# Cross-attention and FFN on one core: three PSUM banks for batch 0's maxima, a new order of SP's transfers, a shift on ScalarE's queue, weights converted in four pieces

## The chip, the core and the metric

The kernel runs on one core of a Trainium2 chip. The metric is device time in microseconds (us) of one execution; smaller is better. TensorE (PE) multiplies, VectorE (DVE), ScalarE (ACT) and GpSimd (POOL) work on tiles, SyncE (SP) only issues transfers. A weight load of TensorE has a row of its own in the profile (PEld), and a transfer issued by an engine's queue is marked SPq or ACTq.

## The reference, cut to what matters

Eight batches of 256 tokens with 128 features, 16 heads of 8 features. x and the context are float32, the mask is all true in these inputs.

```python
x = x + xattn(layernorm(x), ctx, ctx, mask, w_q, w_k, w_v, w_o)
x = x + ffn(layernorm(x), w_gate, w_up, w_down)

def xattn(query, key, value, mask, w_q, w_k, w_v, w_o):
    Q, K, V = heads(query @ w_q.T), heads(key @ w_k.T), heads(value @ w_v.T)
    scores = jnp.where(mask, einsum('bhtd,bhsd->bhts', Q, K) / np.sqrt(DK), -jnp.inf)
    out = einsum('bhts,bhsd->bhtd', softmax(scores), V)
    return merge(out) @ w_o.T

def ffn(x, w_gate, w_up, w_down):          # int32 weights, scaled by 1/127, 384 hidden
    return (silu(x @ wg.T) * (x @ wu.T)) @ wd.T
```

## The kernel before, in words

**Data.** K and Q of a batch are projected as float32 with heads and tokens, split into three bfloat16 parts (main, rest, rest of the rest) whose six products make the scores at nearly float32's accuracy. The parts are written to DRAM (`to_dram`, L201) and read back in another layout (`from_dram`, L180): 48 rows of products for each of 16 heads, plus a row for the mask (`spread_mask`, L193) and two rows for the shift, the negative maximum of each score row (`spread_shift`, L215, 8 KB). Even batches lie in rows 0 to 63 of `q_ops` and `k_ops`, odd ones in rows 64 to 127, so a score matmul takes half of the array's rows. Batches 0 and 1 share buffer 0, batches 2 and 3 buffer 1. Each buffer is first filled with ones: buffer 0 by GpSimd (L1250) and VectorE, buffer 1 by ScalarE (`fill_ones`, L757).

**Two passes over the scores.** The softmax needs each row's maximum before the exponential. So for each head the scores are made once without the shift into a `max_bank` (`max_scores`, L314; two banks, 512 columns), and VectorE reduces them (`head_max`, L907, line L909); a later pass makes them again with the shift as rows of the product (`scores`, L302, into a `score_bank`), ScalarE takes the exponential (`exp`, L665, line L670), and TensorE multiplies with V (`times_v`, L366). The maxima of eight heads are split into two bfloat16 parts (`parts_of_max`, on VectorE L912 for batch 0, on GpSimd L1215 for the others), turned by TensorE (`turn_max`, L358), copied by ScalarE (`copy_max_t`, L673) and sent to the rows of the shift.

**Order of work.** Every engine runs one instruction stream, written out by hand, and waits on semaphores. After a start in which batches 0 and 1 are projected, TensorE runs a prologue (L495 to L515): for k in 0 to 15 `max_head(0, k)`, with the projections of batches 2 and 3, the turns of normalised x and of batch 0's maxima, and dummy matmuls (`keep_warm`, L466, 128 rows, 128 columns) between. A score matmul for head k waits until the head two before it is reduced (`max_done`). Then come stages b = 0 to 6, in which `both(b, k)` (L459) interleaves batch b's shifted scores with batch b+1's scores for the maxima; between these pairs of heads stand all other steps: V products, turns, projections, the FFN of batch b-2. The last stage has batch 7's scores alone. The texts call b = 0 the first stage, b = 1 the second, b = 2 the third.

ScalarE's order in the prologue is L792 to L801: it places V of batch 1, fills `k_ops` 1, copies turned x of batch 2, places V of batch 2, fills `q_ops` 1, copies K and Q of batch 2, turned x and then K and Q of batch 3, V of batch 3, and the turned maxima. In the second stage it converts the FFN weights from int32 in three pieces of 384 columns (`convert_weights`, L762, called at L838, L856, L865). GpSimd (L1243 to L1295) makes constants, zeroes V's six buffers (`fill_v`), splits K and Q (`split_kq`, L1199: 1.2 + 0.6 + 1.2 us), and in each stage splits maxima; in the second stage it does the root and shift of batch 7 (L1276, L1277) ahead of `parts_of_max(2, 0)`.

SP's order (L225 to L298) is one queue: loads, batch 0's writes, batch 0's reads in three groups of heads (0 to 3, 4 to 7, 8 to 15: `heads_from_dram`, L187), batch 1's writes (L247 to L252), batch 1's reads with the mask, the first shift (L259), the load of x for batches 4 to 7, batch 2's writes, and so on.

## Time and profile before

| what | value |
| --- | --- |
| runs shown | 173.84, 175.05, 181.29 us; median 175.05 |
| the profiled execution's own time | 174.08 us |
| its span, first to last instruction | 172.3 us |
| busy over the span | PE 155.0 us (90%), DVE 132.5 (77%), ACT 114.9 (67%), POOL 57.7 (33%) |
| granted TensorE clock, mean | 0.990 of full speed |
| transfers | 17.05 MB, 99 GB/s over the span |

The rows below come from one profiled execution. In a timeline a row has the start, the length of the stretch of like instructions, the engine, the line, the operation, what it writes and reads with their forms, the count, and in brackets how long the engine was idle ahead of it and what ended that. A matmul's length there runs from its issue to its modelled end, so consecutive matmuls overlap. The profile cannot name a transfer as the end of a wait; it then says "issue".

### The profile page before, as it was taken

What the parts mean: (1) busy time and instruction counts of PE and PEld (TensorE: products, weight loads), DVE (VectorE), ACT (ScalarE), POOL (GpSimd) and SP (SyncE); (2) the same over time, 40 slices, a digit from 0 to 9 for tenths busy, and PEclk for the clock granted to TensorE, in tenths of its full rate; (3) what the DMA queues carried; (4) which work ended last, traced back from release to release, by engine and by line L of the source; (5) the groups of instructions that cost most, each with busy time, mean ns of one, the idle gap of its engine ahead of it and who ended that gap; (6) DMA issues with size and microseconds to landing.
All of it is one profiled execution on the core that took longest, in us unless ns stands there. A gap on an engine that the chain in (4) does not pass through costs nothing.

```text
span 172.3 us, 4175 instructions
## 1 busy us (share of the span) xinstructions
PE 155.0 (90%) x1556; PEld 96.4 (56%) x1556; DVE 132.5 (77%) x317; ACT 114.9 (67%) x244; POOL 57.7 (33%) x108
## 2 busy tenths in 40 slices
PE   5977989999987899999999999999899979999693
PEld 5755545455545355555655565555565547646592
DVE  5686887997695958987899789789978952714763
ACT  3366643798997997777857676776678756675130
POOL 8658595233771595060014003200600060100100
PEclk9999996999999999999999999999999999999999
DMA  5669689969399149906400820291000001000011
GB/s 160 192 193 194 177 130 266 253 116 248 98 156 315 51 89 147 316 8 129 63 2 6 169 51 2 32 154 36 0 6 0 32 0 58 10 4 0 0 63 30
DMA packets 17796, 17.05 MB, mean 99 GB/s; under 512 B 1584, under 2 KB 16176, under 8 KB 17104
## 3 DMA queue, kind: packets, MB, share of 16 engines
q1 hardware_dynamic: 17440, 16.51, 41.5%
q8 instruction: 12, 0.20, 0.5%
q10 hardware_dynamic: 336, 0.27, 0.5%
q14 instruction: 8, 0.07, 0.1%
HBM read 9.24 MB, written 7.34 MB: 96 GB/s over the span
## 4 chain that ended last, share of the span: by engine, by line
PE 35%; issue 23%; DVE 20%; POOL 15%; ACT 5%; POOLq 0%; ACTq 0%
DVE neg_max L909 11%; PE score_bank L309 6%; POOL xn L1232 5%; PE pv_bank L468 5%; PE prep_bank L445 3%; PE max_bank L327 3%; POOL rstd L1225 3%; PE ffn_bank L341 2%; PE pv_bank L375 2%; ACT probs L670 2%; PE ffn_bank L345 2%; POOL max_parts L1220 1%; PE post_bank L396 1%; PE prep_bank L362 1%; POOL rstd L1173 1%
## 5 line engine op out<-in xcount | busy, mean ns | idle before, releaser
L909 DVE TENSOR_REDUCE neg_max<-max_bank 128x2 f32<-128x512 f32 x128 | 82.2, 685 | 16.8 <-PE max_bank L327 16.7
L670 ACT ACTIVATE probs<-score_bank 128x512 f32<-128x512 f32 x128 | 69.6, 596 | 13.8 <-PE score_bank L309 13.7
L327 PE MATMUL max_bank<-k_ops,q_ops 49*128 49x256 bf16 x256 | 43.6, 277 | 1.8 <-DVE neg_max L909 0.9
L309 PE MATMUL score_bank<-q_ops,k_ops 51*128 51x256 bf16 x256 | 42.2, 276 | 1.5 <-ACT probs L670 1.1
L375 PE MATMUL pv_bank<-probs,v_ops 128*32 128x256 f32 x480 | 32.2, 385 | 0.0
L309 PEld LDWEIGHTS score_bank<-q_ops,k_ops 51*128 51x128 bf16 x256 | 18.9, 95 | 21.6 <-ACT probs L670 10.4
L1225 POOL TENSOR_TENSOR rstd<-var,minus_half 128x2 f32<-128x2 f32 x8 | 5.7, 708 | 58.8 <-DVE var L1006 58.8
L327 PEld LDWEIGHTS max_bank<-k_ops,q_ops 49*128 49x128 bf16 x256 | 16.8, 95 | 7.3 <-DVE neg_max L909 5.0
L375 PEld LDWEIGHTS pv_bank<-probs,v_ops 128*32 128x32 f32 x480 | 12.7, 109 | 11.1 <-issue 6.1
L755 ACT ACTIVATE tanh<-ffn_bank 128x256 f32<-128x256 f32 x17 | 6.5, 383 | 12.3 <-PE ffn_bank L435 12.3
L468 PE MATMUL pv_bank<-ident_bf 128*128 128x128 bf16 x124 | 12.0, 253 | 1.9 <-POOL ident_bf L1248 1.9
L468 PEld LDWEIGHTS pv_bank<-ident_bf 128*128 128x128 bf16 x124 | 9.5, 116 | 4.6 <-issue 2.5
L1218 POOL CAST max_parts<-neg_max 128x16 bf16<-128x16 f32 x14 | 2.8, 196 | 25.7 <-DVE neg_max L909 25.7
L432 PE MATMUL ffn_bank<-xn_t,wff 128*128 128x256 f32 x36 | 10.9, 384 | 0.0
L445 PE MATMUL prep_bank<-wff,hidden 128*128 128x128 f32 x60 | 9.2, 290 | 1.6 <-DVE hidden L1014 1.6
L435 PE MATMUL ffn_bank<-xn_t,wff 128*128 128x256 f32 x34 | 10.1, 379 | 0.0
L1232 POOL TENSOR_SCALAR xn<-x,moments,rstd 128x128 f32<-128x128 f32 x12 | 9.5, 794 | 0.6
L445 PEld LDWEIGHTS prep_bank<-wff,hidden 128*128 128x128 f32 x60 | 7.5, 191 | 3.5 <-DVE hidden L1014 1.8
L1173 POOL TENSOR_TENSOR rstd<-var,minus_half 128x2 f32<-128x2 f32 x8 | 5.7, 715 | 10.4 <-DVE var L934 10.3
L1207 POOL TENSOR_TENSOR kq_rest<-kq_f,kq_parts 128x512 f32<-128x512 f32 x6 | 6.9, 1157 | 3.8 <-ACT kq_parts L732 3.8
L677 ACT ACTIVATE max_t<-prep_bank 16x256 bf16<-16x256 bf16 x16 | 5.9, 369 | 2.8 <-PE prep_bank L362 2.5
L1011 DVE SCALAR_TENSOR_TENSOR gated<-tanh,ffn_bank 128x256 f32<-128x256 f32 x17 | 7.0, 413 | 1.0 <-ACT tanh L755 1.0
(145 smaller groups left out, 225.3 us busy)
## 6 DMA issues: line engine op xcount, KB each, us to landing
k_ops<-k_rows SPq DMA_DIRECT2D x7, 384.0 KB, 4.5
q_ops<-q_rows SPq DMA_DIRECT2D x7, 384.0 KB, 6.2
k_rows<-kq_parts SPq DMA_DIRECT2D x8, 192.0 KB, 4.3
q_rows<-kq_parts SPq DMA_DIRECT2D x8, 192.0 KB, 3.5
k_rows<-kq_parts SPq DMA_DIRECT2D x8, 128.0 KB, 4.1
q_rows<-kq_parts SPq DMA_DIRECT2D x8, 128.0 KB, 3.4
out<-x_all SPq DMA_DIRECT2D x7, 128.0 KB, 1.9
wff_int<-w_ff SPq DMA_DIRECT2D x1, 576.0 KB, 4.3
```

What stands on the lines that cost most here:

```text
L309: mm = pe.matmul(score_bank[k % 2][:, t * S:(t + 1) * S], rows(k_ops, b, ROWS)[:, k, t * P:(t + 1) * P], rows(q_ops, b, ROWS)[:, k, :], st ...
L327: mm = pe.matmul(max_bank[k % 2][:, t * S:(t + 1) * S], rows(q_ops, b, MAX_ROWS)[:, k, t * P:(t + 1) * P], rows(k_ops, b, MAX_ROWS)[:, k, ...
L375: mm = pe.matmul(to[VCOLS * lane:VCOLS * (lane + 1), g * S:(g + 1) * S], v_ops[b % V_RING][:, t, LANES * g + lane, s], probs[:, (LANES * q ...
L432: return pe.matmul(to[:, 0:S], wff[:, 2 * c], xn2_t[:, :], start=True, stop=True)
L435: pe.matmul(to[:, S:2 * S], wff[:, 2 * c + 1], xn2_t[:, :], start=True, stop=True).then_inc(gate_up, 1)
L445: mm = pe.matmul(to[:, t * P:(t + 1) * P], hidden[:, b % 2, c, t * P:(t + 1) * P], wff[:, 2 * CH + c], start=c == 0, stop=c == CH - 1)
L468: pe.matmul(to[:, 0:P], ident_bf[:, :], ident_bf[:, :], start=True, stop=True)
L670: act.activation(probs[:, k % RING].rearrange("p t s -> p (t s)"), score_bank[k % 2][:, :], ACT.Exp, scale=SCALE).then_inc(probs_ready, 1)
L909: dve.tensor_reduce(neg_max[:, b % 2, :, k], max_bank[k % 2][:, :].rearrange("p (t s) -> p t s", t=TT), AX.X, ALU.max, negate=True).then_i ...
L1173: pool.tensor_tensor(rstd1[:, TT * b:TT * (b + 1)], var1[:, TT * b:TT * (b + 1)], minus_half[:, TT * b:TT * (b + 1)], ALU.pow).then_inc(rs ...
L1225: pool.tensor_tensor(rstd2[:, :], var2[:, :], minus_half[:, 0:TT], ALU.pow).then_inc(rstd2_done, 1)
L1232: ins = pool.tensor_scalar(xn2[:, t], x1[:, b, t], moments2[:, t, 0:1], rstd2[:, t:t + 1], ALU.subtract, ALU.mult)
```

## The change

It has these parts. (1) Batch 0's scores for the maxima go round three banks: `max_bank` 0, `max_bank` 1 and `score_bank` 0 (`bank_of_max`), so for batch 0 head k waits for the reduce of head k-3 instead of k-2; batch 1's first two heads wait until all 16 are reduced. The projections of V for batches 2 and 3 go to `post_bank` and stand at other heads. (2) The dummy matmuls of the prologue use rows 64 to 127 only (`keep_warm_beside`), six or two after each head and ten at the end, where 32 full ones stood. (3) On SP batch 1's K writes and the first Q write stand ahead of the reads of batch 0's heads 8 to 15; the waits for buffer 1's fills move behind. (4) The first shift is issued on ScalarE's queue; buffer 1's K half is filled by GpSimd ahead of the split of batch 3, its Q half by ScalarE behind the first shift. (5) The weights are converted in four pieces of 256, 256, 256 and 384 columns, the first in the second stage and three in the third, and TensorE waits for each piece where the first FFN uses it. (6) On GpSimd root and shift of batch 7 stand behind the first split of batch 2's maxima, and zeroings of V's buffers 4 and 5 move into the first stage.

The diff, cut to its core:

```diff
@@ SP
             heads_from_dram(sp, 0, 1)
-            heads_from_dram(sp, 1, 2)
-            heads_from_dram(sp, 0, 2)
             for part, done in enumerate((k_part1, k_part2, k1_part3)):
                 sp.wait_ge(done, 1 if part == 2 else 2)
                 to_dram(1, 1, part)
-            for part, done in enumerate((q_part1, q_part2, q1_part3)):
-                sp.wait_ge(done, 1 if part == 2 else 2)
-                to_dram(1, 0, part)
-            sp.wait_ge(k_filled[1], 1)
+            sp.wait_ge(q_part1, 2)
+            to_dram(1, 0, 0)
+            heads_from_dram(sp, 1, 2)
+            heads_from_dram(sp, 0, 2)
+            sp.wait_ge(q_part2, 2)
+            to_dram(1, 0, 1)
+            sp.wait_ge(q1_part3, 1)
+            to_dram(1, 0, 2)
             from_dram(sp, 1, 1)
             sp.wait_ge(mask_ready, 1)
             spread_mask(sp, 1)
-            sp.wait_ge(q_filled[1], 1)
             from_dram(sp, 1, 0)
-            spread_shift(0, 0)
+            sp.wait_ge(max_t_ready, 1)
             sp.dma_start(x_all[:, 4:B], x[:, 4:B]).then_inc(x_in[3], 16)
...
+                if b == 0:
+                    sp.wait_ge(k_filled[1], 1)
+                    sp.wait_ge(q_filled[1], 1)
                 if b + 2 < B:
                     from_dram(sp, b + 2, 1)
@@ TensorE
+        def bank_of_max(b, k):
+            return (max_bank[0], max_bank[1], score_bank[0])[k % 3] if b == 0 else max_bank[k % 2]
...
-                    if n >= 2:
-                        pe.wait_ge(max_done, n - 1)
+                    if b == 0 and k >= 3:
+                        pe.wait_ge(max_done, k - 2)
+                    elif b > 0:
+                        pe.wait_ge(max_done, HEADS if n == HEADS else n - 1)
...
+            def keep_warm_beside(n, to):
+                for _ in range(n):
+                    pe.matmul(to[:, 0:P], ident_bf[HALF_ROWS:P, :], ident_bf[HALF_ROWS:P, :], start=True, stop=True)
...
             for k in range(HEADS):
                 max_head(0, k)
-                if k in (0, 3, 4, 6, 11, 13, 14, 15):
-                    keep_warm(4, pv_bank)
+                keep_warm_beside(6 if k in (0, 6, 7, 11, 12, 13, 14, 15) else 2, pv_bank)
                 if k == 1:
                     pe.wait_ge(v_ready, 2)
-                    project_v(2, score_bank[0])
+                if k == 4:
+                    project_v(2, post_bank)
                 if k == 2:
+                    pe.wait_ge(xn1_t_ready, 3)
                     pe.wait_ge(q_rest, 1)
                     project_kq(2)
                 if k == 5:
                     turn_xn1(3, prep_bank)
-                if k == 7:
+                if k == 9:
                     pe.wait_ge(part1_done, 1)
                     project_kq(3)
                 if k == 8:
-                    pe.wait_ge(q_rest, 2)
-                    project_v(3, score_bank[1])
+                    pe.wait_ge(v_ready, 3)
+                    project_v(3, post_bank)
                 if k == 10:
                     turn_max(0, 0, prep_bank)
+            pe.wait_ge(q_rest, 2)
             pe.wait_ge(v_ready, 4)
+            keep_warm_beside(10, pv_bank)
+            pe.wait_ge(max_done, HEADS - 1)
@@ ScalarE
             place_v(1, score_bank[0])
-            fill_ones(k_ops, k_filled)
             copy_xn1_t(2, post_bank)
-            place_v(2, score_bank[0])
-            fill_ones(q_ops, q_filled)
             copy_kq(2)
+            place_v(2, post_bank)
             copy_xn1_t(3, prep_bank)
+            place_v(3, post_bank)
             copy_kq(3)
-            place_v(3, score_bank[1])
             copy_max_t(0, 0, prep_bank)
+            spread_shift(act, 0, 0)
+            act.activation(q_ops[1][:, :, :].rearrange("p h s -> p (h s)").bitcast(F32),
+                           ident[:, 0:1].broadcast_to([P, HEADS * S // 2]), ACT.Copy, bias=ONES_PAIR, scale=0.0)\
+                .then_inc(q_filled[1], 1)
...
+                lo, hi = (2 * c, 2 * c + 2) if c < CH else (2 * CH, 3 * CH)
+                act.activation(wff[:, lo:hi], wff_int[:, lo:hi], ACT.Copy).then_inc(wff_ready, 1)
...
                 exp(b, 5)
+                if b == 2:
+                    convert_weights(1)
...
                 exp(b, 9)
-                if b == 1:
-                    convert_weights(0)
+                if b == 2:
+                    convert_weights(2)
...
                 exp(b, 13)
                 if b == 1:
-                    convert_weights(1)
+                    convert_weights(0)
+                if b == 2:
+                    convert_weights(3)
...
                     copy_xn1_t(7, prep_bank)
-                    convert_weights(2)
@@ GpSimd
             split_kq(2)
-            fill_v(4)
+            fill_k(1)
             split_kq(3)
-            fill_v(5)
 
             for b in range(LAST):
                 if b == 0:
+                    fill_v(4)
                     root_of_x(4)
                     shift_of_x(4)
+                    fill_v(5)
                 if b == 1:
                     split_kq(5)
-                    root_of_x(7)
-                    shift_of_x(7)
                 if b == 2:
                     split_kq(7)
                 parts_of_max(b + 1, 0)
+                if b == 1:
+                    root_of_x(7)
+                    shift_of_x(7)
```

## Rows read from the trace of the kernel before

**Rows 1.** Busy time by stretch: length, PE, PEld, DVE, ACT, POOL, clock, DMA, GB/s.

```profile
14.84:27.33 12.49, 11.97 (x84) 6.37 (x85) 10.40 (x18) 5.37 (x10) 10.02 (x14) 0.98 0.79 166
...
90.60:106.60 16.00, 15.14 (x170) 9.15 (x168) 14.24 (x32) 11.61 (x24) 3.06 (x8) 1.00 0.31 61
```

**Rows 2.** Waits in the prologue: us in total, times, longest.

```profile
DVE neg_max L909 <- PE max_bank L327: 2.6, 4, 1.0
```

**Rows 3.** Timeline of VectorE, prologue: start, length; in brackets idle before.

```profile
15.25 1.34 DVE L909 TENSOR_REDUCE neg_max<-max_bank 128x2 f32<-128x512 f32 x2 [0.99 <-PE max_bank L327]
...
18.25 3.33 DVE L909 TENSOR_REDUCE neg_max<-max_bank 128x2 f32<-128x512 f32 x5 [0.69 <-PE max_bank L327]
...
23.23 4.37 DVE L909 TENSOR_REDUCE neg_max<-max_bank 128x2 f32<-128x512 f32 x7
...
28.01 1.29 DVE L909 TENSOR_REDUCE neg_max<-max_bank 128x2 f32<-128x512 f32 x2
```

**Rows 4.** Chain that ended last, TensorE's pieces in the prologue.

```profile
15.86 0.64 PE score_bank L354 x4
...
16.83 0.63 PE ffn_bank L341 x2
...
17.89 0.32 PE max_bank L327 x2
...
18.21 0.33 PE pv_bank L468 x4
```

**Rows 5.** Timeline of TensorE: two bare heads, later a pair of scores.

```profile
22.81 0.61 PE L327 MATMUL max_bank<-k_ops,q_ops 49*128 49x256 bf16 x4
...
50.12 0.28 PE L309 MATMUL score_bank<-q_ops,k_ops 51*128 51x256 bf16 x1
...
50.13 0.28 PE L327 MATMUL max_bank<-k_ops,q_ops 49*128 49x256 bf16 x1
```

**Rows 6.** Timeline of ScalarE, prologue.

```profile
16.82 1.90 ACT L758 ACTIVATE q_ops<-ident 128x2048 f32<-128x2048 f32 x1
...
22.44 0.59 ACT L732 ACTIVATE kq_parts<-ffn_bank 128x512 bf16<-128x512 f32 x1
...
23.66 0.37 ACT L677 ACTIVATE max_t<-prep_bank 16x256 bf16<-16x256 bf16 x1 [0.35 <-PE prep_bank L362]
```

**Rows 7.** DMA issues: KB, median us to landing; last the tile q_ops, 0 to 50 us.

```profile
q_ops<-q_rows SPq DMA_DIRECT2D x1, 192.0 KB, 4.4
...
k_ops<-mask_bias SPq DMA_DIRECT2D x7, 8.0 KB, 5.1
...
k_ops<-mask_bias ACTq DMA_DIRECT2D x1, 8.0 KB, 2.0
...
DMA to landing us min/median/max: 3.0/5.2/7.2
```

**Rows 8.** Timeline of SP's queue.

```profile
13.44 1.56 SPq L207 DMA_DIRECT2D k_rows<-kq_parts  x3
...
20.67 0.51 SPq L185 DMA_DIRECT2D q_ops<-q_rows  x1
```

**Rows 9.** Busy time of TensorE by stretch with its clock; a reduce of VectorE's timeline.

```profile
27.60:28.00 0.40, 0.40 (x8) 0.50 0.88 239
...
30.25 1.29 DVE L909 TENSOR_REDUCE neg_max<-max_bank 128x2 f32<-128x512 f32 x2 [0.96 <-PE max_bank L327]
```

**Rows 10.** Timeline, second stage: GpSimd's work and TensorE's wait for it.

```profile
48.92 1.16 POOL L1212 TENSOR_TENSOR kq_parts<-kq_rest,kq_parts 128x512 bf16<-128x512 f32 x1
...
52.17 0.20 POOL L1218 CAST max_parts<-neg_max 128x16 bf16<-128x16 f32 x1
...
52.82 0.27 PE L362 MATMUL prep_bank<-ident_bf,max_parts 128*16 128x128 bf16 x2 [1.08 <-POOL max_parts L1220]
```

**Rows 11.** A conversion in ScalarE's timeline; ScalarE's waits in the third stage.

```profile
57.42 0.53 ACT L764 ACTIVATE wff<-wff_int 128x384 f32<-128x384 int32 x1
...
ACT tanh L755 <- PE ffn_bank L435: 1.6, 3, 0.6
```

More of the change, by code:

```diff
@@ L191, in heads_from_dram, with spread_shift @@
                           dram[0].ap()[:, S * lo:S * hi]).then_inc(landed[g], 16)
+        def spread_shift(eng, b, g):
+            first = HALF_ROWS * (b % 2) + SHIFT_ROW
+            eng.wait_ge(max_t_ready, 2 * b + g + 1)
+            eng.dma_start(q_ops[(b // 2) % 2][first:first + 2, HALF * g:HALF * (g + 1)], max_t[g][:, :])\
+                .then_inc(shift_spread[b][g], 16)
         def spread_mask(eng, b):
@@ L213, in all_to_dram @@
                     to_dram(b, side, part)
-            def spread_shift(b, g):
-                first = HALF_ROWS * (b % 2) + SHIFT_ROW
-                sp.wait_ge(max_t_ready, 2 * b + g + 1)
-                sp.dma_start(q_ops[(b // 2) % 2][first:first + 2, HALF * g:HALF * (g + 1)], max_t[g][:, :])\
-                    .then_inc(shift_spread[b][g], 16)
             def store(b):
@@ L272, in _ @@
                 if b == 0:
-                    spread_shift(1, 0)
+                    spread_shift(sp, 1, 0)
                     all_to_dram(3, 1)
@@ L281, in _ @@
                     all_to_dram(5, 0)
-                    spread_shift(2, 0)
+                    spread_shift(sp, 2, 0)
                 elif b == 2:
@@ L287, in _ @@
                     all_to_dram(7, 0)
-                    spread_shift(3, 0)
+                    spread_shift(sp, 3, 0)
                 elif b + 1 < B:
-                    spread_shift(b + 1, 0)
+                    spread_shift(sp, b + 1, 0)
                 if b >= 4:
@@ L326, in max_scores @@
                         pe.wait_ge(k_spread[b], 32)
-                mm = pe.matmul(max_bank[k % 2][:, t * S:(t + 1) * S],
+                mm = pe.matmul(bank_of_max(b, k)[:, t * S:(t + 1) * S],
                                rows(q_ops, b, MAX_ROWS)[:, k, t * P:(t + 1) * P],
@@ L431, in project_gate @@
                 pe.wait_ge(xn2_t_ready, b + 1)
+                if b == 0 and c:
+                    pe.wait_ge(wff_ready, c + 1)
                 return pe.matmul(to[:, 0:S], wff[:, 2 * c], xn2_t[:, :], start=True, stop=True)
@@ L443, in project_down @@
                     pe.wait_ge(hidden_done, CH * (b + 1))
+                    if b == 0:
+                        pe.wait_ge(wff_ready, CH + 1)
                 for c in range(CH):
@@ L562, in _ @@
                     if b == 2:
-                        pe.wait_ge(wff_ready, CH)
+                        pe.wait_ge(wff_ready, 1)
                         pe.wait_ge(part1_done, 6)
@@ L755, in gate_tanh @@
                 act.activation(tanh[:, n % 2], of[:, 0:S], ACT.Tanh, scale=0.5 * WEIGHT_SCALE).then_inc(tanh_ready, 1)
-            def fill_ones(ops, filled):
-                act.activation(ops[1][:, :, :].rearrange("p h s -> p (h s)").bitcast(F32),
-                               ident[:, 0:1].broadcast_to([P, HEADS * S // 2]), ACT.Copy, bias=ONES_PAIR, scale=0.0)\
-                    .then_inc(filled[1], 1)
             def convert_weights(c):
+                lo, hi = (2 * c, 2 * c + 2) if c < CH else (2 * CH, 3 * CH)
                 act.wait_ge(wff_loaded, 16)
-                act.activation(wff[:, CH * c:CH * (c + 1)], wff_int[:, CH * c:CH * (c + 1)], ACT.Copy)\
-                    .then_inc(wff_ready, 1)
+                act.activation(wff[:, lo:hi], wff_int[:, lo:hi], ACT.Copy).then_inc(wff_ready, 1)
             def last_gate_tanh(c, of):
@@ L1234, in normalise_x1, with fill_k @@
                 ins.then_inc(xn2_done, 1)
+            def fill_k(i):
+                pool.memset(k_ops[i][:, :, :].rearrange("p h s -> p (h s)").bitcast(F32), ONES_PAIR)\
+                    .then_inc(k_filled[i], 1)
             def fill_v(i):
@@ L1249, in _ @@
                                    pattern=[[-1, P]], channel_multiplier=1).then_inc(ident_ready, 1)
[L1250 to L1251 removed]
+            fill_k(0)
             pool.wait_ge(consts_ready, 1)
```

6 lines of the change are left out of this document (2 added, 4 removed).

## The prediction

> **What bounds the kernel now.** I read the busy time by stretch first. Batch 0 is handled in a prologue (14.84 to 27.33 us) in which TensorE makes the 16 heads' scores for the maxima and VectorE reduces them; then come eight stages, one a batch. From the fourth stage on a stage is 16.00 us with TensorE busy for 15.14 of it [rows 1], and no edit reaches these stages. What can move lies ahead of 75 us.
>
> In the prologue VectorE is busy 10.40 of 12.49 us [rows 1], and the waits there show that it waited four times for TensorE, 2.6 us in all [rows 2]. 0.99 us of that is before the first head; the other 1.6 us is between heads [rows 3]. With two banks TensorE can be two heads ahead; when a projection stands between two heads VectorE runs dry. The chain that ended last runs through TensorE there [rows 4]. The second stage has a wait of another kind, on GpSimd, which I come to below.
>
> The profiled execution took 174.08 us (span 172.3, 1.78 around it). The runs shown are 173.84, 175.05 and 181.29; leaving out the last as a disturbed one, the two others' middle is 174.45, 0.37 above the profiled execution. I make the sum against 174.08 and add 0.37 at the end.
>
> **Three banks and warmers on the other half of the array.** TensorE's new order, priced from rows: a head between half-array work takes 0.215 us (four matmuls start 0.11 apart, [rows 5]); next to work that fills the array it takes 0.32 [rows 4], so a change between the two costs about 0.11. V's projection takes 0.64, K and Q together 0.63 + 0.43 = 1.06, four warmers 0.33 with their change, so 0.055 each [rows 4]. The new warmers use rows 64 to 127, as the second of the pairs of scores does later, and such pairs start 0.01 us apart [rows 5]; so I count six of them as 0.32 beside the head's second matmul, a head with six as 0.43, with two as 0.215. A turn I take as 0.32, like a head with its change.
>
> From 14.84, when the first reads have landed, TensorE ends head 0 at 15.27, 1 at 15.48, 2 with the projection at 16.86, 3 at 17.08, 4 with V at 18.04, 5 with a turn at 18.68, 6 at 19.11, 7 at 19.54, 8 with V at 20.50, 9 with K and Q at 21.88, and it starts head 10 at 21.88. A head's result is there 0.41 us after its first matmul (15.25 after 14.84, [rows 3]). VectorE reduces a head in 4.37/7 = 0.62 us where it never waits, 3.33/5 = 0.67 in another stretch [rows 3]. Head 10 can be reduced from 22.29, and the six left take 3.7 to 4.0 us: the end is at 26.0 to 26.3, where it is 23.23 + 4.37 = 27.60 now. TensorE's first head of batch 1 waits for that last reduce (max_done 16) and its two matmuls follow: result at about 26.7, against 28.01 [rows 3]. **Gain 1.3 us.** Bounds: 1.5 with the faster reduce; if the warmers don't run beside the heads, each head costs its 0.055 times two or six more, below.
>
> What hides the rest: ScalarE loses one 1.90 us fill to GpSimd, and the other [rows 6] moves behind the first shift. K and Q of batch 3 are projected by 21.9; their two copies, 0.59 us the second and the first as long, end about 1.15 us later, the copy of the maxima takes 0.37 [rows 6], so the shift is issued at 23.5, its issue takes 0.65 or so, and the fill ends at 26.1. The first exponential can't start before 26.6. That cover is 0.5 us; beyond it every delay of ScalarE is a delay of the first stage. On GpSimd the fill of 1.8 us (it filled the other buffer in 1.80) stands ahead of batch 3's split and takes the place of a zeroing of V; what waits for that split is a write that SP issues 10 us later.
>
> **SP's order.** Batch 1's writes start at 12.5 instead of 13.44, ahead of the reads of batch 0's heads 8 to 15, and those move from 12.5 and 13.0 to about 14.6 and 15.1 behind four writes. With the 4.4 us that this read needed to land [rows 7] they are there at 19.5, and TensorE wants head 8 at 19.54, VectorE its result at 20.5. So the slack is 0 to 0.5 us and I charge nothing; with the tile's longest landing, 7.2 us [rows 7], it is 22.3. Batch 1's last read is issued at 20.67 now and had landed by 27.34, when batch 1's first head ran: at most 6.7 us [rows 8]. Its writes are now all issued a little sooner, so I expect it issued at 20 and landed by 26.3; a charge of 0 to 0.4, and I take 0. No wait on it shows now, so this part alone gains nothing: it keeps the shorter prologue from running into a transfer.
>
> **The first shift on ScalarE's queue.** Issued at 23.5, it must land by 26.2. A transfer of the same 8 KB landed 2.0 us after its issue on ScalarE's queue and, at the median of seven, 5.1 us on SP's [rows 7]. The nearest row is ScalarE's: 25.5, in time. With 5.1 it is 28.6, and the first stage starts 2.3 us later than worked out. The Trainium skill, DMA: Bandwidth & Descriptors, section "Issuing engines are not separate DMA queues", says that transfers of all issuing engines run on the same 16 DMA engines and that a second issuer saves only issue time; by that the 5.1 us would hold. So far these rows speak against it, though they come from different moments.
>
> **The clock.** From about 27 to 30 us the granted clock is 0.50, the 1.2 GHz level [rows 9]; before it fell TensorE had been waiting between heads, for a few tenths of a microsecond each time, since about 23. In it VectorE waits 0.96 us for the third head of batch 1 [rows 9]. If the denser warmers keep 2.4 GHz, that wait goes, nearly all; if not, nothing does. No row tells which; both ends are 0 and 0.96, and I take the middle, **0.5 us**.
>
> **Second stage: GpSimd's order.** Batch 2's first half of the maxima is split on GpSimd only at 52.17, behind batch 7's root and shift. TensorE has stood 1.08 us for it when it goes on at 52.82 [rows 10], so it was free at 51.74. The split now comes first; GpSimd is done with batch 5 at 48.92 + 1.16 = 50.08 [rows 10], and the eighth maximum is there too by then, so the parts are ready at about 50.6, before TensorE asks. **Gain 1.05 us**; root and shift come out when they do now, since the variance is what they wait for. Late next are the two exponentials ahead of this turn, and they are done by 51.7, so I take nearly all of it; the lower end is 0.6, if ScalarE, which hardly rests in this stage, binds later in it.
>
> **Weights in four pieces.** Three conversions of 384 columns take 0.53 to 0.56 us each in the second stage [rows 11]. After the change one of 256 (0.4, scaled) is left there and 0.4 + 0.4 + 0.55 = 1.35 us moves to the third. There ScalarE waits 1.6 us for gates before three of its tanh [rows 11], each behind one of the moved pieces or shortly after, and that absorbs most of it. I charge **0.1**; the ends are a gain of 0.7 (two pieces less in the second stage let it run ahead) and a loss of 0.7 (half of what moves stays uncovered). TensorE's added waits for a piece come one pair of heads or more after it.
>
> **Sum:** 1.3 + 0.5 + 1.05 - 0.1 = 2.75 us; 174.08 - 2.75 = 171.33, and with 0.37 **171.7 us**.
>
> **Rivals.**
> (A) The clock stays at 2.4 GHz all through: 1.4 + 0.96 + 1.05 = 3.4, 171.0 us. For it: more warmers, and no change of array use between them and the heads. Against it: they fill only half the array.
> (B) The shift lands late, as on SP's queue: minus 2.3, so 174.0 us, no change to be measured. The rule cited above is this case. For it: SP's bulk writes of batch 2 start at the same moment. Against it: the 2.0 us row.
> (C) The warmers cost their time in the line: a head with two or six of them takes 0.11 us more than counted, ten times ahead of head 10, so about 1.0 of the prologue's 1.3 goes: 172.7 us. Against it: the pairs 0.01 us apart; for it: no row has these warmers.
> (D) On the slower side: batch 0's later heads land late. It decides from 20.05 on, when VectorE would run dry at head 8. At 7.2 us they land at 22.3 and head 8 is reduced 2.2 us late; everything on TensorE behind it moves too, and the pause brings the low clock (another 0.96 at most): 1.3 - 2.2 - 0.96 + 1.05 - 0.1 = -0.9, so 175.4 us. Against it: 4.4 us with the same bytes in the queues.
> (E) The change doesn't do what it says: VectorE is no sooner at the end since the projections, not the banks, hold TensorE back. In part it is so, and the sum has it: without them 16 heads would take 16 x 0.62 = 9.9 us from 15.25, and end at 25.2, not 26.2.
>
> **How the numbers follow.** Forecast 0.50, A 0.20, B 0.08, C 0.12, D 0.05, other small shortfalls 0.05. Two per cent of the time is 3.5 us, about what a measurement of this kernel can tell from no change. Forecast, B, C and most of D lie within it; A is at its edge, and half of it and some of the forecast's upper spread make 0.25 for faster; slower by over 2% needs D with more than I priced, 0.04. The range runs from 170.2 (A with the better ends, 3.4 + 0.8) to 173.7 (nearly B).
>
> **What would show it.** Right: VectorE's first reduce of batch 1 at 26.4 to 27.0 and no gap over 0.3 us between heads 1 and 9; the wait of TensorE on GpSimd's parts at about 50 us gone; the first exponential at 26.6 to 27.0; third stage no longer than now (15.9). Wrong: a pause of TensorE at head 8 (D); a pause of 1 us or more ahead of the first scores with VectorE already done (B); TensorE never idle in the prologue and the end later than 26.6 (C). The clock's row from 26 to 31 us decides between the forecast and A.

## The result, and the profile after

| what | before | after |
| --- | --- | --- |
| median of 20 runs each | 174.51 us | 173.56 us |
| ratio after/before, 95% interval | | 0.9926 [0.9900, 0.9952] |
| the profiled execution's own time | 174.08 us | 172.40 us |
| its span | 172.3 us | 170.6 us |

The ratio is 1.3 us of 174.5. The forecast was 2.75 us (ratio 0.984): the sign came out, and a little under half of the size did. The ratio leaves out the runs that took over 1.5% longer than the fastest of their kernel (four of 20 before, five of 20 after), the medians do not. The profiled execution of after is 1.2 us under its kernel's median, so the traces below tell where time goes, and the ratios how much it is over all runs.

The first place to look is the start of each stage. These are the starts of the first exponential of stages one to four in ScalarE's timeline, before and after, with the difference:

```
stage     before    after    gained up to here
first     27.97     27.69    0.28
second    43.20     42.65    0.55
third     59.73     57.53    2.20
fourth    75.05     73.37    1.68
```

Up to the second stage I had worked out 1.8 us (prologue and clock) and 0.55 came. Over the second and third stage I had worked out 0.95 (1.05 - 0.1), and 1.13 came. So the miss lies ahead of the second stage. Timeline of the prologue's end after the change, all engines:

```profile
23.51 0.36 SPq L265 DMA_DIRECT2D x_all<-x  x1
23.52 0.77 ACTq L199 DMA_DIRECT2D q_ops<-max_t  x1
23.91 1.91 SPq L216 DMA_DIRECT2D k_rows<-kq_parts  x3
...
24.56 0.94 PE L486 MATMUL pv_bank<-ident_bf 64*128 64x128 bf16 x14
...
25.48 0.68 DVE L931 TENSOR_REDUCE neg_max<-max_bank 128x2 f32<-128x512 f32 x1
...
27.24 0.27 PE L317 MATMUL score_bank<-q_ops,k_ops 51*128 51x256 bf16 x1 [1.74 <-DMA q_ops<-max_t]
...
27.78 1.29 DVE L931 TENSOR_REDUCE neg_max<-max_bank 128x2 f32<-128x512 f32 x2 [1.15 <-PE max_bank L337]
```

VectorE's last reduce of batch 0 ends at 25.48 + 0.68 = 26.16; it was 27.60 [rows 3]. That is the shorter prologue as worked out. But TensorE has been standing since 25.50, and goes on at 27.24 only: the first shifted scores wait 1.74 us for the shift that ScalarE's queue issued at 23.52. (So the profile can name a transfer as the end of a wait: here the bracket does.) The first reduce of batch 1 is at 27.78, against 28.01 [rows 3]. The chain of work that ended last has the transfer as its own piece:

```profile
23.52 3.59 DMA q_ops<-max_t
```

Busy time by stretch (columns as in [rows 1], the clock third from the end):

```profile
14.84:26.30 11.46, 10.25 (x129) 7.02 (x126) 10.59 (x19) 5.48 (x10) 10.77 (x12) 1.00 0.87 192
26.30:28.40 2.10, 1.16 (x15) 0.83 (x16) 0.91 (x4) 0.71 (x2) 1.12 (x3) 0.98 1.08 320
28.40:31.80 3.40, 3.40 (x32) 1.95 (x29) 2.84 (x10) 2.03 (x5) 0.00 (x0) 0.51 0.56 131
31.80:41.00 9.20, 8.93 (x109) 4.83 (x108) 8.71 (x22) 8.40 (x19) 4.69 (x12) 1.00 0.90 191
```

VectorE works 10.59 of 11.46 us in the prologue. Then comes the pause, and behind it 3.4 us at a granted clock of 0.51, which is the 1.2 GHz level. Before, the low stretch lay at 27 to 30 us [rows 9]; it has moved and has not gone. The second stage and the third, timeline:

```profile
49.50 0.20 POOL L1240 CAST max_parts<-neg_max 128x16 bf16<-128x16 f32 x1
...
51.01 0.28 PE L372 MATMUL prep_bank<-ident_bf,max_parts 128*16 128x128 bf16 x2
...
55.74 0.43 ACT L782 ACTIVATE wff<-wff_int 128x256 f32<-128x256 int32 x1
...
70.35 0.52 ACT L782 ACTIVATE wff<-wff_int 128x384 f32<-128x384 int32 x1
```

The split of batch 2's maxima starts at 49.50 where it started at 52.17, and the turn has no bracket, so TensorE waits for nothing; before it waited 1.08 us there [rows 10]. A piece of 256 columns of the weights takes 0.43 us, one of 384 takes 0.52.

### The profile page after: what moved, and what is told of

It is laid out like the page before. It is cut to its first block, busy times and chain, and to the rows that moved or that the text cites. A ratio compares the mean times of both kernels' runs of the same rounds, so it can differ in the third digit from the quotient of the medians.

```text
span 170.6 us, 4259 instructions
## 1 busy us (share of the span) xinstructions
PE 153.5 (90%) x1598; PEld 98.0 (57%) x1598; DVE 132.6 (78%) x317; ACT 113.5 (67%) x244; POOL 59.4 (35%) x109
## 4 chain that ended last, share of the span: by engine, by line
PE 36%; issue 23%; DVE 17%; POOL 13%; ACT 7%; DMA 2%; POOLq 0%; ACTq 0%
DVE neg_max L931 9%; PE score_bank L317 7%; POOL xn L1254 6%; PE pv_bank L482 4%; PE pv_bank L385 4%; PE prep_bank L459 3%; POOL rstd L1247 3%; ACT probs L692 2%; DMA q_ops<-max_t 2%; PE ffn_bank L351 1%; PE post_bank L406 1%; PE ffn_bank L355 1%; ACT kq_parts L754 1%; POOL max_parts L1242 1%; PE max_bank L337 1%
## 5 line engine op out<-in xcount | busy, mean ns | idle before, releaser
L931 DVE TENSOR_REDUCE neg_max<-max_bank 128x2 f32<-128x512 f32 x123 | 79.1, 685 | 14.6 <-PE max_bank L337 14.5
L337 PE MATMUL max_bank<-k_ops,q_ops 49*128 49x256 bf16 x246 | 41.2, 277 | 0.6
L482 PE MATMUL pv_bank<-ident_bf 128*128 128x128 bf16 x92 | 9.1, 269 | 1.9 <-POOL ident_bf L1274 1.9
L482 PEld LDWEIGHTS pv_bank<-ident_bf 128*128 128x128 bf16 x92 | 7.9, 123 | 3.0 <-POOL ident_bf L1274 1.9
L1036 DVE TENSOR_TENSOR hidden<-ffn_bank,gated 128x256 f32<-128x256 f32 x17 | 7.2, 424 | 0.6
```

Source lines behind the costliest of these rows:

```text
L337: mm = pe.matmul(bank_of_max(b, k)[:, t * S:(t + 1) * S], rows(q_ops, b, MAX_ROWS)[:, k, t * P:(t + 1) * P], rows(k_ops, b, MAX_ROWS)[:, k ...
L482: pe.matmul(to[:, 0:P], ident_bf[:, :], ident_bf[:, :], start=True, stop=True)
L931: dve.tensor_reduce(neg_max[:, b % 2, :, k], bank_of_max(b, k)[:, :].rearrange("p (t s) -> p t s", t=TT), AX.X, ALU.max, negate=True).then ...
L1036: dve.tensor_tensor(hidden[:, b % 2, c], of[:, S:2 * S], gated[:, n % 2], ALU.mult).then_inc(hidden_done, 1)
```

## The experiments

All times stand beside runs of the kernel before on the same chip. "us of the ratio" below is a difference of two ratios by 174.5. Each kernel has 4 to 12 runs, and its interval is 0.3 to 0.6% to either side. Against the change (0.9900 to 0.9952) the intervals of four kernels lie clear of it: the shift left out, the shift on SP's queue alone, that with 24 warmers, and that with three pieces of weights. Against the kernel with the shift on SP's queue (0.9785 to 0.9889) SP's old order and the full warmers are clear of it. The other differences touch or overlap, and are as good as the trace beside them.

**What the shift's wait costs.** Leave the first shift out (heads 0 to 7 of batch 0 are then made without their maxima subtracted):

```diff
-                    if k % HALF == 0:
+                    if k % HALF == 0 and (b or k):
                         pe.wait_ge(shift_spread[b][k // HALF], 16)
...
-                if b:
+                if b and (b > 1 or g):
                     act.wait_ge(shift_spread[b - 1][g], 16)
...
-            spread_shift(act, 0, 0)
```

> The changed kernel without the first shift: heads 0 to 7 of batch 0 take their exponential without the maxima subtracted (that transfer and the wait for it are left out). This prices the wait. Theory: the first scores start with the last reduce, 26.2 us, the first exponential at 26.6, VectorE's first reduce of batch 1 at 26.7; time 1.0 to 1.2 us under the changed kernel, more (up to 1.8) if the low clock from 28 to 32 us goes too. Rival (something else is due at 27.2, batch 1's last read for example): no change.

Measured: 170.19 us, ratio 0.9792 [0.9744, 0.9839]; that is 2.3 us of the ratio under the changed kernel. The first exponential is at 26.22, and the clock is 1.00 throughout. So the wait, with the clock behind it, is worth more than the 1.45 us that were missing.

**Is it the queue, or what runs beside it?** First the shift on SP's queue, ahead of the load of x:

```diff
             from_dram(sp, 1, 0)
-            sp.wait_ge(max_t_ready, 1)
+            spread_shift(sp, 0, 0)
             sp.dma_start(x_all[:, 4:B], x[:, 4:B]).then_inc(x_in[3], 16)
...
-            spread_shift(act, 0, 0)
```

> The changed kernel with its first shift issued on SP's queue, just ahead of the load of x, as in the kernel before. Theory (the shift's landing sets the start of the first stage, and what slows it is SP's bulk that is issued at the same moment, 23.5 us): on SP the shift is ahead of that bulk in one queue and lands sooner, within 3 us; TensorE's wait before the first scores shrinks from 1.74 to 1.2 us or less, the time falls by 0.3 to 0.6 us against the changed kernel. Rival (ScalarE's queue is the faster one, and without it the landing is as late as the mask's on SP, 5.1 us): the wait grows to 3 us and the time rises by about 1 us. Rival (a small transfer takes about 3.6 us from either queue): within 0.2 us of the changed kernel.

Measured: 171.25 us, ratio 0.9837 [0.9785, 0.9889], 1.6 us of the ratio better than the change, and more than I expected. Timeline:

```profile
20.22 0.27 PE L337 MATMUL score_bank<-k_ops,q_ops 49*128 49x256 bf16 x1 [0.66 <-DMA q_ops<-q_rows]
...
24.01 0.79 SPq L199 DMA_DIRECT2D q_ops<-max_t  x1
24.85 0.37 SPq L265 DMA_DIRECT2D x_all<-x  x1
...
26.20 0.27 PE L317 MATMUL score_bank<-q_ops,k_ops 51*128 51x256 bf16 x1 [0.21 <-DVE neg_max L930]
```

The shift is issued half a microsecond later than in the changed kernel, on the queue that I had taken to be the slow one, and it is there by 26.20, within 2.19 us. TensorE waits for VectorE's maxima then, not for a transfer. (Head 8 waited 0.66 us for its reads in this execution, and 1.18 us in the one with three pieces of weights below: that is rival D's mechanism.)

Then the shift left on ScalarE's queue, and SP made to hold the load of x and batch 2's writes until it has landed:

```diff
-            sp.wait_ge(max_t_ready, 1)
+            sp.wait_ge(shift_spread[0][0], 16)
             sp.dma_start(x_all[:, 4:B], x[:, 4:B]).then_inc(x_in[3], 16)
```

> The changed kernel, with SP waiting until the first shift has landed before it issues the load of x for batches 4 to 7 and batch 2's writes. Theory (SP's bulk slows the shift): the shift, still issued at 23.5 on ScalarE's queue, lands in about 2 us, at 25.5; TensorE's wait falls from 1.74 to 0.2 us or less, the first exponential comes at 26.7 instead of 27.7; the time falls by up to 1 us unless the bulk's 2 us of delay returns as a wait of VectorE for x in the first stage. Rival (3.6 us whatever else runs): the wait stays at 1.5 to 1.8 us, the time is the same or worse.

Measured: 172.24 us, ratio 0.9864 [0.9827, 0.9900]. Timeline:

```profile
22.44 0.78 ACTq L199 DMA_DIRECT2D q_ops<-max_t  x1
...
24.56 0.36 SPq L265 DMA_DIRECT2D x_all<-x  x1
...
24.68 0.27 PE L317 MATMUL score_bank<-q_ops,k_ops 51*128 51x256 bf16 x1 [0.25 <-DMA q_ops<-max_t]
...
29.38 0.49 DVE L945 BATCH_NORM_STATS2 stats<-x_all 128x6 f32<-128x128 f32 x2 [1.17 <-DMA x_all<-x]
```

Without the bulk beside it the same 8 KB on the same queue are there after 2.24 us. (This execution took 173.60 us, 1.4 above its kernel's median, and it began the prologue 1.0 us sooner than that of the change, so only the difference of its two times is compared.) What was held is late in its turn: VectorE waits 1.17 us for x here. That this gives part of the gain back is likely, and not shown for the other runs.

Then the shift made 1.4 us sooner (turn, split and copy moved ahead of K and Q of batch 3), on ScalarE's queue as in the change:

```diff
                 if k == 9:
+                    pe.wait_ge(xn1_t_ready, 4)
+                    turn_max(0, 0, prep_bank)
                     pe.wait_ge(part1_done, 1)
                     project_kq(3)
...
-                if k == 10:
-                    turn_max(0, 0, prep_bank)
...
-            copy_kq(3)
             copy_max_t(0, 0, prep_bank)
             spread_shift(act, 0, 0)
+            copy_kq(3)
...
-                if k == HALF:
+                if k == HALF - 1:
                     parts_of_max(0, 0)
```

> The changed kernel with the first shift made earlier: VectorE splits the maxima right after head 7's reduce instead of head 8's, TensorE turns them behind head 9 instead of head 10 and ahead of the projection of batch 3, ScalarE copies and sends them ahead of batch 3's K and Q. Theory (the first stage waits for the shift alone): it is issued at about 21.8 instead of 23.5, lands by 25.5 even at 3.6 us, the wait of 1.74 us goes, the first exponential comes at 26.6 to 26.9, and the time falls by about 1 us against the changed kernel (ratio to before about 0.987). Rival (batch 1's last read or ScalarE's fill binds next): the wait shrinks by less than half, the time by less than 0.5 us.

Measured: 173.69 us, ratio 0.9970 [0.9929, 1.0011]. This failed. In the profiled execution (171.53 us) the shift is issued at 22.14 and SP's load of x at 22.14 too, since both wait for the same copy:

```profile
21.43 0.27 PE L372 MATMUL prep_bank<-ident_bf,max_parts 128*16 128x128 bf16 x2 [0.90 <-DVE max_parts L939]
...
22.14 0.36 SPq L265 DMA_DIRECT2D x_all<-x  x1
22.14 0.77 ACTq L199 DMA_DIRECT2D q_ops<-max_t  x1
...
26.41 0.27 PE L317 MATMUL score_bank<-q_ops,k_ops 51*128 51x256 bf16 x1 [0.27 <-DMA q_ops<-max_t]
```

Sooner issued, it took 4.27 us instead of 3.72: the bulk came sooner too. The early turn has a price of its own: TensorE stands 0.90 us for VectorE's split, and VectorE's last reduce of batch 0 ends at 26.80 instead of 26.16. Most of its other runs are near 173.7. The ten from 173.1 us on have mean clocks of 0.971 to 0.995, where the profiled one has 1.00, so TensorE was at the low level for some time in them; what held them no trace shows.

Last, the kernel with the shift on SP's queue once more, with SP's old order (later heads' reads ahead of batch 1's writes):

```diff
             heads_from_dram(sp, 0, 1)
+            heads_from_dram(sp, 1, 2)
+            heads_from_dram(sp, 0, 2)
...
             to_dram(1, 0, 0)
-            heads_from_dram(sp, 1, 2)
-            heads_from_dram(sp, 0, 2)
```

> The changed kernel with the first shift on SP's queue (as the run of that name, which took 171.25 us at the median, ratio 0.9837) and in addition batch 0's later heads read ahead of batch 1's writes, as in the kernel before. Theory (the new order of SP only risks head 8, where that run's profile shows a wait of 0.66 us for the later heads, and no wait for batch 1's reads was there before): the wait at head 8 goes, and batch 1's last read, issued 0.5 to 1 us later, still lands before the first stage at 26.5: same time or up to 0.5 us less. Rival (with the shorter prologue batch 1's reads are due in time only in the new order): a wait of TensorE for batch 1's reads at 26 to 27 us of 0.5 us or more, time up by as much.

Measured: 173.22 us, ratio 0.9935 [0.9904, 0.9966], 1.7 us of the ratio worse than with the new order. Timeline:

```profile
21.81 0.53 SPq L188 DMA_DIRECT2D q_ops<-q_rows  x1
23.40 0.80 SPq L199 DMA_DIRECT2D q_ops<-max_t  x1
...
28.35 0.37 PE L317 MATMUL score_bank<-q_ops,k_ops 51*128 51x256 bf16 x1 [2.97 <-DMA q_ops<-max_t]
```

Batch 1's last read (384 KB, of Q) is issued at 21.81 instead of 20.86, 1.6 us ahead of the shift, and the read of K, as large, at 20.72 instead of 18.50. The read of Q lands 6.3 us after its issue, at 28.1, and the shift just behind it; with the new order the read takes 4.7 us and is there at 25.6. The shift takes 4.95 us. This execution took 175.90 us, 2.7 above its kernel's median, so the size is this execution's own; but all 12 runs have a mean clock of 0.98 to 0.99, where the six with the new order have 0.997 to 1.00. SP's new order, which I had priced at nothing, is what lets the shift land in time on SP's queue.

There is one more landing with the old order, in the kernel before with only GpSimd's order changed (a run that comes below, 173.64 us):

```profile
23.78 0.80 SPq L218 DMA_DIRECT2D q_ops<-max_t  x1
24.63 0.37 SPq L260 DMA_DIRECT2D x_all<-x  x1
...
27.47 0.37 PE L309 MATMUL score_bank<-q_ops,k_ops 51*128 51x256 bf16 x1 [0.29 <-DMA q_ops<-max_t]
```

The landings side by side (TensorE's first shifted score less the issue, "at most" where TensorE waited for something else). On SP's queue with the new order, ahead of the bulk: 2.19 to 2.39 at most in five executions, and 3.66 at most in the sixth, the 178.82 us one with full warmers. On ScalarE's queue with the bulk held: 2.24. On ScalarE's queue beside bulk issued at the same moment: 3.72 and 4.27, and 3.68 at most with 44 warmers below. On SP's queue with the old order: 3.69 and 4.95, though the shift stood ahead of the bulk. So neither queue is the fast one; what is in flight decides. How much a head start of the shift over the bulk would do on ScalarE's queue was not tried: on SP's queue the load of x comes 0.84 us behind it.

**What the clock costs.** 44 warmers instead of 10 between the last head and the first stage, shift as in the change:

```diff
-            keep_warm_beside(10, pv_bank)
+            keep_warm_beside(44, pv_bank)
```

> The changed kernel with 44 instead of 10 dummy matmuls at the end of the prologue, so that TensorE has work (34 x 0.055 = 1.9 us) while it waits for the first shift. Theory (the pause of 1.74 us is what brings the low clock from 28.4 to 31.8 us): the clock stays at 1.00 there, the first scores come no later (27.2), the first stage is 0.4 to 0.9 us shorter, the time 0.4 to 0.9 us under the changed kernel. Rival (dummy matmuls on half the rows don't hold the clock, or the drop comes from elsewhere): a stretch of 0.50 as long as before, no gain.

Measured: 171.94 us, ratio 0.9863 [0.9817, 0.9910], 1.1 us of the ratio better than the change; the first exponential is at 26.95, in an execution that began the prologue 0.8 us sooner. Busy time by stretch:

```profile
24.00:25.00 1.00, 1.00 (x24) 1.00 (x20) 1.00 (x3) 1.00 (x1) 0.92 (x2) 1.00 0.77 213
...
28.00:29.00 1.00, 1.00 (x14) 0.52 (x14) 0.96 (x3) 0.94 (x4) 0.00 (x0) 1.00 0.57 164
```

TensorE never stands in these stretches, and the clock (third from the end) stays at 1.00 where the change has 0.51. The first scores come 1.04 us after VectorE's last reduce, in the change 1.08, so the warmers save nothing there; they keep 2.4 GHz behind it. From the first exponential of the first stage to that of the second it takes 14.38 us here (14.39 with the shift left out), in the change 14.96, before 15.23.

The same idea with the shift on SP's queue, 24 warmers:

> The changed kernel with the first shift on SP's queue ahead of the load of x, and 24 instead of 10 warmers between the last head of the prologue and the first stage. Theory: with the shift in time TensorE's pause is only some tenths of a us, the clock stays at 1.00 already, and the 14 more warmers (0.055 us each, 0.8 us) end before the last reduce: the same as with the shift moved alone, 171.3 us, ratio 0.982 to 0.985. Rival: in part of the executions the shift still comes late and the clock falls; then the warmers hold it and the median is 0.5 us or more lower, ratio under 0.981.

Measured: 171.40 us, ratio 0.9830 [0.9786, 0.9874]: the theory, nothing added. Timeline of VectorE:

```profile
26.44 2.64 DVE L930 TENSOR_REDUCE neg_max<-max_bank 128x2 f32<-128x512 f32 x4
...
29.96 0.49 DVE L944 BATCH_NORM_STATS2 stats<-x_all 128x6 f32<-128x128 f32 x2 [0.88 <-DMA x_all<-x]
```

Here the first stage starts 0.70 us sooner than in the kernel with the shift moved alone (first exponential 26.34 against 27.04), and the second starts at the same 41.72 in both: VectorE waits for x until 29.96 in either. (The 0.70 is about head 8's wait for its reads, 0.66 us in that execution and absent in this one, and not a gain of the warmers.) In these two traces the load of x is the next limit.

**The other parts, one by one.** GpSimd's order in the second stage alone, in the kernel before:

```diff
                 if b == 1:
                     split_kq(5)
-                    root_of_x(7)
-                    shift_of_x(7)
...
                 parts_of_max(b + 1, 0)
+                if b == 1:
+                    root_of_x(7)
+                    shift_of_x(7)
```

> The kernel before with GpSimd's new order in the second stage alone (root and shift of batch 7 behind the first split of batch 2's maxima). Theory (the term of the prediction, 1.05 us, and 1.1 us seen in the changed kernel's second stage): TensorE's wait of 1.08 us at 52.8 goes, the time falls by 1.0 to 1.2 us, ratio 0.993 to 0.994, so this one line is worth as much as the whole change as made. Rival (with the prologue unchanged another wait takes its place, ScalarE's three conversions in that stage above all): 0 to 0.5 us.

Measured: 173.12 us, ratio 0.9898 [0.9847, 0.9948]. From the first exponential of the second stage to that of the fourth it takes 74.55 - 43.81 = 30.74 us, before 75.05 - 43.20 = 31.85: 1.11 us gained, and the forecast had 1.05. By the runs it is 1.8 us, with an interval of 0.9 to 2.7. This one edit is worth about what the whole change is.

Three pieces of weights as before, shift on SP's queue:

> The changed kernel with the first shift on SP's queue and the weights converted in three pieces in the second stage, as in the kernel before. Prediction's term: 0.1 us for the four pieces (ends a gain of 0.7 and a loss of 0.7). Theory (ScalarE has little rest in the second stage and most of the moved work is covered by waits for gates in the third): without the move the second stage is 0.3 to 0.6 us longer and the third shorter by 0.2, so the time is 0.1 to 0.4 us above that run's. Rival (no effect beyond 0.1 us either way).

Measured: 171.04 us, ratio 0.9804 [0.9761, 0.9848]. From the second stage's first exponential to the fourth's: 71.89 - 41.16 = 30.73 us with three pieces, 72.43 - 41.72 = 30.71 with four. With four pieces, three of them in the third stage, the second stage is 0.5 us shorter (14.88 against 15.40) and the third 0.5 longer (15.83 against 15.33); moving them buys nothing.

Two banks for batch 0's maxima, shift on SP's queue:

```diff
-            return (max_bank[0], max_bank[1], score_bank[0])[k % 3] if b == 0 else max_bank[k % 2]
+            return max_bank[k % 2]
...
-                    if b == 0 and k >= 3:
-                        pe.wait_ge(max_done, k - 2)
+                    if b == 0 and k >= 2:
+                        pe.wait_ge(max_done, k - 1)
```

> The changed kernel with the first shift on SP's queue, but batch 0's maxima in two banks as before (head k waits for the reduce of head k-2); everything else of the change is kept. Theory: the third bank carries most of the shorter prologue, since TensorE can get only two heads ahead and VectorE runs dry behind each projection (heads 3, 5, 9 and 10): VectorE's last reduce of batch 0 ends 0.7 to 1.3 us later, near 27, and the run is 0.7 to 1.3 us above the one with three banks, ratio 0.988 to 0.992. Rival (E of the prediction): it is the projections' places and the warmers, not the banks, that shorten the prologue; then the end moves by less than 0.3 us.

Measured: 172.01 us, ratio 0.9874 [0.9818, 0.9929], 0.65 us of the ratio above three banks, with intervals that overlap. Timeline of VectorE:

```profile
17.62 3.76 DVE L930 TENSOR_REDUCE neg_max<-max_bank 128x2 f32<-128x512 f32 x6 [0.69 <-PE max_bank L337]
...
23.01 3.68 DVE L930 TENSOR_REDUCE neg_max<-max_bank 128x2 f32<-128x512 f32 x6 [0.63 <-PE max_bank L337]
```

It runs dry for 0.69 and 0.63 us behind projections, and its 16 reduces take from 14.99 to 26.69, 11.70 us; with three banks they take from 15.48 to 25.95, 10.47 us, in the execution with 24 warmers. In the kernel that differs by the banks alone (shift on SP's queue, 10 warmers) they take from 15.45 to 26.66, 11.21 us, but head 8's wait of 0.66 us is in it. So the third bank saves 0.5 to 1.2 us of the prologue in these traces; the runs alone do not show it.

Warmers over all 128 rows, shift on SP's queue:

```diff
-                    pe.matmul(to[:, 0:P], ident_bf[HALF_ROWS:P, :], ident_bf[HALF_ROWS:P, :], start=True, stop=True)
+                    pe.matmul(to[:, 0:P], ident_bf[:, :], ident_bf[:, :], start=True, stop=True)
```

> The changed kernel with the first shift on SP's queue, but the warmers of the prologue over all 128 rows as before (same number, same places), so that they can't run beside a head's scores. Theory: warmers on half of the rows cost nothing in the line because they run beside the scores; full ones cost 0.055 us each and 0.11 at each change, some 32 ahead of head 10, so TensorE reaches head 10 about 1.5 to 2.5 us later and VectorE's last reduce ends 0.8 to 1.8 us later; ratio 0.988 to 0.995. Rival: TensorE has slack enough with three banks; the end moves by less than 0.3 us.

Measured: 173.55 us, ratio 0.9968 [0.9934, 1.0002], 2.3 us of the ratio above the same kernel with half-array warmers: more than the theory's 1.8, and far from the rival. Its profiled execution took 178.82 us, 5 us above the median, so only the runs' times are used here.

**The next limit tried.** 24 warmers, shift on SP's queue, and x of batch 4 (128 KB) loaded ahead of batches 5 to 7:

```diff
-            sp.dma_start(x_all[:, 4:B], x[:, 4:B]).then_inc(x_in[3], 16)
+            sp.dma_start(x_all[:, 4], x[:, 4]).then_inc(x_in[3], 16)
+            sp.dma_start(x_all[:, 5:B], x[:, 5:B]).then_inc(x_in[4], 16)
```

> The changed kernel with the first shift on SP's queue, 24 warmers at the prologue's end, and the load of x for batches 4 to 7 (512 KB) in two: batch 4 (128 KB) first, batches 5 to 7 behind it. Theory: with the shift in time the first stage's start is 0.7 us sooner (first reduce of batch 1 at 26.44 instead of 27.14), and that is lost again at 29.96, where VectorE waits 0.88 us for x; with 128 KB first, x of batch 4 is there by about 28.5, the wait goes and the 0.7 us is kept: 170.7 us, ratio 0.978 to 0.980. Rival: the wait for x has slack behind it (another wait of about the same end, the second shift or GpSimd's root, takes its place), or the smaller load lands no sooner beside batch 2's writes; then it is 171.3 us, ratio 0.982 to 0.984.

Measured: 172.97 us, ratio 0.9877 [0.9816, 0.9938], no better than without it. Timeline:

```profile
25.19 3.14 SPq L216 DMA_DIRECT2D k_rows<-kq_parts  x3
...
29.15 0.48 DVE L945 BATCH_NORM_STATS2 stats<-x_all 128x6 f32<-128x128 f32 x2
...
30.64 0.40 SPq L273 DMA_DIRECT2D ctx_all<-ctxT  x1
...
36.72 0.68 PE L365 MATMUL ffn_bank<-wvo,ctx_all 128*128 128x128 f32 x4 [1.77 <-DMA ctx_all<-ctxT]
```

The wait for x is gone (no bracket at 29.15). But the three writes of K take 3.14 us to issue here, the load of the context behind them is issued at 30.64 (28.59 in the kernel without this edit), and TensorE stands 1.77 us for it at 36.72, with a clock of 0.50 after. The second stage starts at 43.40 instead of 41.72. Four of its six runs have a mean clock of 0.988 to 0.990, where those with one load have 0.998 to 1.00, so a low stretch is not this execution's alone. That the split of the load caused the slower writes is not shown: with one load and three pieces of weights the same writes took 2.66 us to issue.

The best of the kernels that leave nothing out are those with the shift on SP's queue and SP's new order: 0.9837 with the change otherwise whole, 0.9804 with three pieces of weights, intervals overlapping, and both clear of the change's.

## Why the prediction was half right

**The prologue (1.3 us): right in size, not collected.** The last reduce came at 26.16, inside the 26.0 to 26.3 worked out, but the first exponential only 0.28 us sooner than before. The warmers beside the heads cost nothing there: in the change the matmuls of heads 0 to 2 start 0.11 us apart with warmers between them, as the bare heads did before. Full ones cost 2.3 us, so rival C falls. What the third bank adds to the projections' new places (E) is 0.5 to 1.2 us in the traces, and open by the runs.

**The first shift: the step that failed.** The text said "The nearest row is ScalarE's: 25.5, in time." It landed at about 27.1. The 2.0 us of [rows 7] was a transfer of the mask at another moment; I took the moment's price for the queue's. A nearer row stood in the trace before, the same transfer on SP's queue:

```profile
24.06 0.79 SPq L218 DMA_DIRECT2D q_ops<-max_t  x1
...
27.33 0.39 PE L309 MATMUL score_bank<-q_ops,k_ops 51*128 51x256 bf16 x1
```

At most 3.27 us passed there; from 23.5 that is 26.8, too late for 26.2. The prediction had the cause in hand, as the argument for rival B (SP's bulk starts at the same moment), and gave it 0.08. Its sign for B is what the trace shows, a pause of over 1 us ahead of the first scores with VectorE done: 1.08 us from 26.16 on. Holding the bulk brought the landing from 3.72 to 2.24 us on the same queue. B's price was 2.3 us by the 5.1 us row; the runs show 2.3 too when the shift is left out, but part of that is the clock, so the equal numbers are luck. The rule of the Trainium skill that stood beside B (DMA: Bandwidth & Descriptors, "Issuing engines are not separate DMA queues") agrees with these runs: the landing was 2.2 to 2.4 us on either queue at its best, and 3.69 to 4.95 in company, again on either.

**The clock (0.5 us): missed by the same step.** Denser warmers do keep 2.4 GHz, as rival A had it, in the profiles without a long pause of TensorE ahead of the first stage: with the shift on SP's queue in the new order, with it left out and with 44 warmers the clock is 1.00 from 22 to 34 us. In the change ten warmers end at 25.50 and the shift comes 1.74 us later. Of the first stage's 15.23 us the change took off 0.27, the shift left out and the 44 warmers 0.84 and 0.85, so the term would have been nearer its upper end of 0.96. Filling the pause gives 1.1 us of the ratio.

**SP's order (0): mis-sized.** Head 8 was not held by its reads in the profiled execution of the change, and was in two others (0.66 and 1.18 us). That the order "alone gains nothing" in the kernel before was not tried; the shift needs it, for 1.7 us of the ratio, when it goes on SP's queue.

**GpSimd's order (1.05): right, in size and cause.** 1.11 us alone, and the wait of 1.08 us is gone. **The weights (-0.1): right in sum, by luck.** 0.02 us lies between three pieces and four. The sum let waits for gates absorb most of what moved to the third stage; that stage grew by 0.5 us (by the first exponentials 15.32 before, not the 15.9 of the prediction, and 15.84 after, so the sign "no longer than now" failed), and the 0.5 that the second stage gained, which the sum had only as an end, paid for it.

Together: 1.8 worked out ahead of the second stage, 0.55 in the trace; 0.95 behind it, 1.13 in the trace. What stays open is why the changed kernel's median lies 1.2 us above its profiled execution. The clock goes with part of it: eight of its 20 runs have a mean clock of 0.99, as the profiled one has, and a median of 172.7 us, the other twelve have 0.969 to 0.989 and 173.9. With the shift left out all six runs have 1.00, and their median lies 0.1 us from the profiled execution. So a pause that varies with the shift's landing is the likely cause, but no trace of a slower run shows it.

## What to carry to other kernels

A small transfer on which a stage waits takes the price of the moment, so put it on the queue ahead of the bulk that the same event releases, rather than on a second queue beside it, and see that the large reads ahead of it in that queue have drained. When a duration is taken from a row, compare what else was in flight, and look first for the same transfer in the kernel before. Where an early engine will meet a transfer, work out the pause too: here TensorE paid 1.74 us of it again in clock, with 3.4 us at half.

## What was unexpected of the hardware

VectorE's first split of the maxima (both of its inputs are `neg_max`, in SBUF) took 0.17 us before, beside a zeroing by GpSimd. It is longer in the changed kernel, beside a GpSimd operation that reads SBUF. Timeline after:

```profile
20.19 1.15 POOL L1234 TENSOR_TENSOR kq_parts<-kq_rest,kq_parts 128x512 bf16<-128x512 f32 x1
...
20.84 0.53 DVE L937 TENSOR_TENSOR max_parts<-neg_max 128x16 bf16<-128x16 f32 x1
```

GpSimd's operation ends at 21.34, VectorE's at 21.37. In the kernel with the earlier turn they end at 21.04 and 21.07, and the split shows as 1.00 us. In the kernel with the shift on SP's queue, where the split starts at 21.24 and GpSimd's operation ends at 21.36, it takes 0.16 us. So it waits for GpSimd's to end, and the wait is shown as length, not as idle time. The Trainium skill, SBUF — State Buffer, section "SBUF: two separate sides", says that a VectorE operation with two SBUF inputs and a GpSimd operation reading SBUF share ports by an exclusive lock that the first to start holds for its whole instruction; these traces agree.
